# Context keys and values of two layers made two stages ahead, and two stages between layers 2 and 3 made one

**Profile.** One profiled execution on the slowest core, in us unless ns is written; L12 is line 12 of the kernel. 1 busy time (PEld: TensorE's weight loads), 2 busy tenths in 40 slices (PEclk: granted clock), 3 DMA queues, 4 the chain that ended last, 5 costly groups with the idle time before them and its releaser, 6 DMA issues. The chain is left out here.

```text
span 3153.9 us, 57659 instructions
## 1 busy us (share of the span) xinstructions
PE 2548.8 (81%) x21718; PEld 2052.0 (65%) x21720; DVE 1454.1 (46%) x2908; ACT 736.8 (23%) x1277; POOL 673.0 (21%) x1059
## 2 busy tenths in 40 slices
PE   7879997669788898999399799469348879869990
PEld 3857775335577555999388677357137768659990
DVE  3266664765455431111477455421476745531115
ACT  1133332443122210111122222012123323212220
POOL 2832221121222100122122111023111211113331
PEclk8889998889899999999699999779578979979995
DMA  8100001000200000887100200125000000069992
GB/s 311 50 28 1 0 1 32 0 0 1 75 1 0 28 1 30 320 319 284 57 0 0 95 1 0 32 78 140 27 16 0 1 4 0 22 214 328 327 304 83
DMA packets 162900, 253.03 MB, mean 80 GB/s; under 512 B 17232, under 2 KB 123888, under 8 KB 162544
## 3 DMA queue, kind: packets, MB, share of 16 engines
q1 hardware_dynamic: 153584, 230.62, 21.2%
q0 software_dynamic: 9216, 21.06, 2.5%
HBM read 220.51 MB, written 31.13 MB: 80 GB/s over the span
## 5 line engine op out<-in xcount | busy, mean ns | idle before, releaser
L3294 PE MATMUL te_pU<-te_xsT,te_wu 128*128 128x128 f32 x1952 | 236.0, 278 | 1.7 <-DMA te_wg<-in_L_ffn_gate 1.0
L3294 PEld LDWEIGHTS te_pU<-te_xsT,te_wu 128*128 128x128 f32 x1952 | 233.6, 195 | 5.5 <-issue 2.5
L3315 PE MATMUL te_pY<-te_wd,te_hT 128*128 128x256 f32 x976 | 220.8, 379 | 0.0
L3315 PEld LDWEIGHTS te_pY<-te_wd,te_hT 128*128 128x128 f32 x976 | 180.7, 190 | 22.1
L2046 PE MATMUL x_pS<-x_qT,x_kx 32*128 32x128 f32 x1536 | 164.5, 288 | 0.7 <-ACT x_mT L2197 0.7
L2041 PE MATMUL x_pS<-x_kx,x_qT 32*128 32x256 f32 x768 | 144.7, 433 | 21.0 <-ACT x_mT L2197 16.7
L2233 DVE TENSOR_REDUCE x_mx<-x_pS 128x8 f32<-128x1024 f32 x96 | 117.2, 1220 | 89.8 <-PE x_pS L2041 87.8
L2175 ACT ACTIVATE x_Pr<-x_pS 128x1024 f32<-128x1024 f32 x96 | 98.3, 1023 | 251.2 <-PE x_pS L2051 251.2
L2051 PE MATMUL x_pS<-x_mT,take 32*128 32x128 f32 x1536 | 154.6, 275 | 0.0
L1107 PE MATMUL x_pB<-early,x_xlT 128*128 128x384 f32 x384 | 137.2, 501 | 4.6 <-DVE x_qn L1334 3.0
L2046 PEld LDWEIGHTS x_pS<-x_qT,x_kx 32*128 32x128 f32 x1536 | 121.9, 190 | 1.5 <-ACT x_mT L2197 1.1
(11 more groups left out here) (610 smaller groups left out, 5837.0 us busy)
## 6 DMA issues: line engine op xcount, KB each, us to landing
te_wu<-in_L_ffn_w_upT SPq DMA_DIRECT2D x39, 1024.0 KB, 5.4
te_wd<-in_L_ffn_w_downT SPq DMA_DIRECT2D x39, 1024.0 KB, 5.5
te_wu<-in_L_ffn_up SPq DMA_DIRECT2D x22, 1024.0 KB, 5.0
te_wg<-in_L_ffn_gate SPq DMA_DIRECT2D x22, 1024.0 KB, 7.1
te_wd<-in_L_ffn_down SPq DMA_DIRECT2D x22, 1024.0 KB, 7.9
ao_got<-ys_slots SPq DMA_DIRECT2D x16, 512.0 KB, 6.3
moe_wu<-in_L_ffn_W SPq DMA_DIRECT2D x8, 1024.0 KB, 5.0
moe_wd<-in_L_ffn_W SPq DMA_DIRECT2D x8, 1024.0 KB, 8.8
```

The source lines that it names most:

```text
L3294: ins = pe.matmul(out[g][:, m, :], w[:, k, bass.ts(PER * g + m, P)], xsT[:, k, :], start=(k == 0), stop=(k == KD - 1))
L3315: ins = pe.matmul(pY[u][:, 0, :], hT[:, k, :], wd[u][:, k, :], start=(k == 0), stop=(k == KH - 1))
```

**Timings so far.**

| | us |
|---|---|
| time, median of 3 runs (lowest, highest) | 3150.45 (3149.98, 3159.14) |
| profiled execution, its own time | 3155.78 |
| its span | 3153.9 |
| PE busy, of the span | 2548.8 (81%) |
| DVE busy | 1454.1 (46%) |
| ACT busy | 736.8 (23%) |
| layer 1's last stage: its first DMA issue, last ACT copy of `XT` | 1511.02, 1551.71 |
| layer 2's cross-attention: its second slice of 70 us (1850 to 1920), PE busy | 65.69 at a granted clock of 1.00 |
| layer 3's cross-attention: 2580 to 2650, PE busy | 64.29 at a granted clock of 1.00 |
| the same: 2515 to 2580, PE busy | 45.35 of 65.00 at a granted clock of 0.73 |
| layer 2's last stage: first DMA issue, last ACT copy of `XT` | 2211.22, 2273.74 |
| penalties: first and last DVE instruction | 2275.12, 2327.74 |

**Computes.**

```python
# layers 2 and 3, cross-attention onto the context (layer 2 with a mask and its weights transposed)
q = (x @ Wq); k = (ctx @ Wk); v = (ctx @ Wv)              # 16 heads of 16
attn = softmax(einsum('bhqd,bhkd->bhqk', q, k) * SCALE)
x = layernorm(x + einsum('bhqk,bhkd->bhqd', attn, v) @ Wo + bo)
# layer 2, experts: each takes its own rows, the outputs are added by row
out = (einsum('ekf,efd->ekd', h, W2) + b2[:, None, :]) * route_vals[..., None]
x = layernorm(x + zeros.at[routes].add(out))
# layer 3, attention with penalties on the scores
g = sigmoid(x @ Wg + bg); Z_I = g; Z_J = swapaxes(g, 1, 2)
res = (1 - Z_I) * maximum(1 - Z_I - Z_J, 0) + Z_I * minimum(1 - Z_I + Z_J, 1)
scope = clip(power(s - 2, 1 - g) + 2 - abs_ij, 1e-32, 1)
scores = scores + log(maximum(res * scope, 1e-32))
```

**Change tried.** Layer 2's context keys and values are all made in layer 1's last stage (`add_outputs` of `ao1`), those of layer 3 in layer 2's last stage, by the new `ContextProducts`: PE multiplies into two alternating PSUM banks, 512 columns at a time, and ACT copies each bank to on-chip memory. The keys go behind the cross-attention's weights in the region `first`, the values to a tensor `spare` (the shared expert's output is read from it first). The weights of the cross-attentions are requested at the end of the expert stages before. `attention16` then projects only q for layers 2 and 3 and reads keys and values from memory. Layer 2's last stage and layer 3's penalties become one unrolled stage, `add_outputs_and_penalties`: the biases of all groups are laid out by 16 small DMAs instead of 4, the gates are made by ACT's Sigmoid instead of Exp, add and DVE's reciprocal, the transposed gates by small matmuls, part of the minimum by GpSimd. Of layer 2's experts, only the first one's weights are requested ahead; the second one's request is in the expert stage, and the buffers of the first serve afterwards for the loaded outputs.

```diff
@@ -74,8 +74,10 @@
         self.a3 = Weights16(self, second, "a3", wq="L3_attn_Wq", wk="L3_attn_Wk", wv="L3_attn_Wv", bq="L3_attn_bq_cols",
                             bk="L3_attn_bk_cols", bv="L3_attn_bv")
         self.pen = PenaltyWeights(self, self.a3)
+        self.keys2 = self.x2.take(KD, NB * P)
         self.x3 = Weights16(self, first, "x3", wq="L3_xattn_Wq", wk="L3_xattn_Wk", wv="L3_xattn_Wv", wo="L3_xattn_Wo",
                             bo="L3_xattn_bo")
+        self.keys3 = self.x3.take(KD, NB * P)
...
         super().__init__(core, after.region, "pen")
         self.at = after.at
         self.wgc, self.bgt, self.dist = self.take(KD), self.take(1), self.take(P)
+        self.weight = self.take(NB, P)
...
@@ -2011,6 +2019,11 @@
                         pe.wait_ge(v_copied, b)
                     pe.wait_ge(kv_staged, b + 1)
                     value().then_inc(v_ready, 1)
+                elif kv:
+                    if not first:
+                        pe.wait_ge(q_stored, b)
+                    hold(pe, core)
+                    project(pq, (wq,), core.XT, b).then_inc(q_ready, 1)
...
             def value(b, w):
-                act.wait_ge(v_ready, b + 1)
-                act.wait_ge(o_ready, b)
-                act.copy(pair_halves(V[w]), pv.rearrange("p (a i d) -> p a i d", i=PAIR, d=DH)).then_inc(v_copied, 1)
+                if kv:
+                    act.wait_ge(o_ready, b)
+                    hold(act, core)
+                    src = values_of[:, b, :]
+                else:
+                    act.wait_ge(v_ready, b + 1)
+                    act.wait_ge(o_ready, b)
+                    src = pv
+                act.copy(pair_halves(V[w]), src.rearrange("p (a i d) -> p a i d", i=PAIR, d=DH)).then_inc(v_copied, 1)
...
+                elif kv:
+                    src = keys_of[:, :, bass.ts(b, P)]
                 else:
                     dve.wait_ge(k_ready, b + 1)
                     src = pk
                 dve.wait_ge(t_ready[1], b)
+                if kv:
+                    hold(dve, core)
...
-    attention16(core, a, "x2", core.x2, bo=True, mask=(out, back), after=[lists, core.a3, core.pen])
-
-
-def l3_xattn(core, a, tables):
-    attention16(core, a, "x3", core.x3, bo=True, after=[tables])
+
+def l2_xattn(core, a, mask, lists, values):
+    attention16(core, a, "x2", core.x2, bo=True, mask=(mask.out, mask.back), after=[lists, core.a3, core.pen],
+                kv=(core.keys2, values))
+
...
-        self.wu = [sb(f"wu{i}", [P, KD, FH]) for i in range(2)]
-        self.wd = [sb(f"wd{i}", [P, KH, D]) for i in range(2)]
+        both = sb("first", [P, 2 * NB * P])
+        self.wu, self.wd = [both[:, 0:KD * FH].rearrange("p (k n) -> p k n", k=KD)], [
+            both[:, KD * FH:].rearrange("p (k n) -> p k n", k=KH)]
+        self.outputs = both[:].rearrange("p (b d) -> p b d", b=NB)
...
-        for t in range(2):
-            self.request_expert(sp, a, t, t)
+        self.request_expert(sp, a, 0, 0)
...
 
         @block.sync
         def _(sp):
+            lists.request_expert(sp, a, 1, 1)
             for t in range(2, E8):
                 sp.wait_ge(y_ready, H * (t + 1))
                 lists.request_expert(sp, a, t, t % 2)
+            for later in after:
+                later.request(sp, a)
...
+class ContextProducts:
+
+
+    def __init__(self, s, core, early, keys, values):
+        self.core, self.early, self.keys, self.values = core, early, keys, values
+        self.pkv = [s.ps(f"pkv{i}", [P, GT]) for i in range(2)]
+        self.ready, self.stored = s.sem("kv_ready"), s.sem("kv_stored")
+        self.made, self.taken = 0, 0
+
+    def free(self, pe):
+        if self.made >= 2:
+            pe.wait_ge(self.stored, self.made - 1)
+        self.made += 1
+        return self.pkv[(self.made - 1) % 2]
+
+    def make_keys(self, pe, g):
+        for m in range(KD):
+            out = self.free(pe)
+            for k in range(KD):
+                ins = pe.matmul(out[:], self.early.wk[:, k, bass.ts(m, P)], self.core.CT[:, k, bass.ts(g, GT)],
+                                start=(k == 0), stop=(k == KD - 1))
+            ins.then_inc(self.ready, 1)
+
+    def make_values(self, pe, g):
+        for b in range(G * g, G * (g + 1), 2):
+            out = self.free(pe)
+            for i in range(2):
+                for k in range(KD):
+                    ins = pe.matmul(out[:, i * D:(i + 1) * D], self.core.CT[:, k, bass.ts(b + i, P)], self.early.wv[:, k, :],
+                                    start=(k == 0), stop=(k == KD - 1))
+            ins.then_inc(self.ready, 1)
+
+    def filled(self, act):
+        self.taken += 1
+        act.wait_ge(self.ready, self.taken)
+        return self.pkv[(self.taken - 1) % 2]
+
+    def store_keys(self, act, g):
+        for m in range(KD):
+            src = self.filled(act)
+            act.copy(self.keys[:, m, bass.ts(g, GT)], src[:]).then_inc(self.stored, 1)
+
+    def store_values(self, act, g):
+        for b in range(G * g, G * (g + 1), 2):
+            src = self.filled(act)
+            act.copy(self.values[:, b:b + 2, :].rearrange("p b d -> p (b d)"), src[:]).then_inc(self.stored, 1)
...
-                    ins.then_inc(pb_ready, 1)
+            context[0].wait(pe)
+            for g in range(NG):
+                kv.make_keys(pe, g)
+            for g in range(NG):
+                kv.make_values(pe, g)
                 pe.wait_ge(xn_ready, g + 1)
                 pe.wait_ge(xT_stored, g + 1)
                 for k in range(KD):
@@ -3865,19 +3828,19 @@
         def _(act):
             if out is not None:
                 return
-            with act.Fori(0, NG) as g:
-                if b2:
-                    act.wait_ge(wT_ready, g + 1)
-                    act.copy(wT[:], pw[:]).then_inc(wT_stored, 1)
+            for g in range(NG):
+                kv.store_keys(act, g)
+            for g in range(NG):
+                act.wait_ge(shared_used, g + 1)
+                kv.store_values(act, g)
                 act.wait_ge(xT_ready, g + 2)
-                hold(act, core)
                 for k in range(KD):
                     ins = act.copy(core.XT[:, k, bass.ts(g, GT)], T[:, k, :, :].rearrange("p q t -> p (q t)"))
                 ins.then_inc(xT_stored, 1)
...
-                elif d:
+                else:
                     steps.then(dve.tensor_tensor(r[:], core.X[:, here, :], shared[:, here, :], ALU.add))
+                    dve.sem_inc(shared_used, 1)
...
+def add_outputs_and_penalties(core, a, name, W, b2, got, keys, values, weight):
+
+
+    BASE = float(np.log(P - 2.0))
+    flat = "p q t -> p (q t)"
+    with Stage(core, name) as s:
+        kv = ContextProducts(s, core, core.x3, keys, values)
+        bgt, dist, wgc = core.pen.bgt, core.pen.dist, core.pen.wgc
...
+        @block.sync
+        def _(sp):
+            for g in range(NG):
+                sp.dma_start(got[:, G * g:G * (g + 1), :],
+                             core.YS[g * GT:(g + 1) * GT].rearrange("(b p) d -> p b d", p=P)).then_inc(arrived[g], 16)
+                if g == 0:
+                    sp.wait_ge(cleared, 1)
+                    for c in range(NG):
+                        for q in range(G):
+                            at = ROWS * c + E8 * q
+                            sp.dma_start(biases[at:at + E8, q, :], a[b2]).then_inc(loaded, 16)
+            sp.wait_ge(loaded, 16 * NG * G)
+
...
+            def least(g):
+                u = g % 2
+                if g >= 2:
+                    pool.wait_ge(weight_ready, g - 1)
+                pool.wait_ge(rest_ready, g + 1)
+                pool.tensor_tensor(t2[u][:], oz[u][:], over_queries(zj[u]), ALU.add).then_inc(least_steps, 1)
+                pool.wait_ge(least_steps, 2 * g + 1)
+                pool.tensor_scalar(t2[u][:], t2[u][:], 1.0, 0.0, ALU.min, ALU.add).then_inc(least_steps, 1)
+                pool.wait_ge(least_steps, 2 * g + 2)
+                pool.tensor_tensor(t2[u][:], t2[u][:], zi[u][:], ALU.mult).then_inc(least_ready, 1)
...
+            for g in range(NG):
+                root(g)
+                if g:
+                    least(g - 1)
+                store(g)
...
+        @block.tensor
+        def _(pe):
+            pe.transpose(pw[:, 0, :], W[:].rearrange("p b e -> p (b e)"), core.ident[:]).then_inc(wT_ready, 1)
+
+            def bias(g):
+                if g:
+                    pe.wait_ge(pb_used, g)
+                at = slice(ROWS * g, ROWS * (g + 1))
+                for n in range(0, G, 2):
+                    ins = pe.matmul(pb[:, n:n + 2, :], WT[at, :], biases[at, n:n + 2, :], start=True, stop=True)
+                ins.then_inc(pb_ready, 1)
+
+            def turn_back(g):
+                pe.wait_ge(xn_ready, g + 1)
+                if g:
+                    pe.wait_ge(xT_stored, g)
+                for k in range(KD):
+                    for q in range(G):
```

(190 more changed lines are left out.)

90 lines of the change are left out of this document (58 added, 32 removed).

**Outcome.** New time over old: 0.9716, so faster.

| | before | after |
|---|---|---|
| time, median of 4 runs beside each other (lowest, highest), us | 3153.9 (3149.98, 3159.14) | 3064.77 (3063.22, 3066.26) |
| ratio | | 0.9716, 95% interval 0.9698 to 0.9735 |
| span of the profiled execution, us | 3153.9 | 3063.8 |

What follows compares the result with a forecast made beforehand. The prediction took PE to bound the two cross-attentions, with slack in the last stages; -64 + 4 - 30 = -90 us gave 3061 us, with 3044 to 3082 holding it 8 times in 10.

Steps and rivals of the forecast that it cites:

- -64 us for the two cross-attentions: Cross-attentions of layers 2 and 3: k and v leave each of 16 turns per layer, -61 to -67 us, likeliest -64.
- +4 us for layer 1's last stage: Layer 1's last stage: about 22 us of keys and first values before the first transposes, mostly covered by DVE's work; +4 us.
- -30 us for the merged stage: Layer 2's last stage and the penalties, made one: 87 us instead of 117, so -30 us.
- 2.1 us a turn: Cross-attentions: PE time spent on k and v in a turn, 3.2/3 + 3.1/3; 1.9 to 2.1 us counted as saved.
- the first sum: Merged stage: starts at about 21 us instead of 14, as 16 bias DMAs take 9 us to issue, against 2.25 for 4.
- 53 us of DVE's work and 13 of waits: Merged stage: DVE has about 4 x 8.5 + 3 x 4.4 + 6 us; waits for PE and ACT come at the end.
- the reciprocals, 3.35 us in each group: Merged stage: DVE sheds the reciprocal in each of four groups, 3.35 us each, and other steps.
- The strongest way to the other side: All moved multiplications run exposed at half clock, 2 x 63 us, outweighing both gains: 3182 us; slower was given 0.02.

**Why the prediction was right on the whole, and where it missed.**

The prediction was 3061 us, by a sum of -64 us for the two cross-attentions, +4 us for layer 1's last stage and -30 us for the merged stage. The kernel took 3064.8 us, within the range of 3044 to 3082. The direction and the mechanism were right: the cross-attentions were bound by PE, and the last stages had room. That the total came within 4 us is luck: the cross-attentions were credited with 15 us too much and the merged stage with 13 us too little, and smaller differences elsewhere, among them -4.5 and +2.4 us in stages that the change doesn't touch, nearly cancel too.

**The main cause.** The multiplications for context keys and values left stages in which PE was the limit (busy 64 to 66 of 70 us at the full clock) and went into stages in which it waited for DVE and DMA. With them put back alone, the kernel took 3112.0 us instead of 3064.8, so they are worth some 47 us, 44 of them in the two cross-attentions. Putting only the columns back into the turn, with keys and values still read from memory, brought 52 us back (3116.9 us): it was PE's columns that had bound the turn, and not the hand-overs of k, v and the staged context. The other 43 us come from layer 2's last stage and the penalties made one, 118.0 to 75.2 us: the gates made by ACT's Sigmoid, the biases loaded ahead of three of the four output loads, and the overlap that the merge allows.

**The cross-attentions: right mechanism, wrong size.** The prediction took 2.1 us a turn and 16 turns in each of two layers, -64 us. Measured were -23.6 us in layer 2 (with its mask) and -25.5 us in layer 3, -49.1 in sum. The time between exponentials shows the turn: 4.42 + 6.84 = 11.26 us before, 4.41 + 5.12 = 9.53 after in layer 3; 5.27 + 7.81 = 13.08 and 5.26 + 6.08 = 11.34 in layer 2, a little over 1.7 us in both. The 2.1 us were read from the busy time of two groups (3.2 and 3.1 us for three turns), and each such time holds the full duration of the last record, which overlaps with what comes next (four records of 256 columns: 3 x 0.216 + 0.379 = 1.03 us). What PE is really held for is the spacing. In layer 1's last stage after the change, 16 such records of 256 columns without a gap took 3.62 us, 0.216 us apart, while one record lasts 0.379 us; the same spacing by column gives 1.73 us for the k and v of a turn (4 records of 256 and 8 of 128 columns). By the Trainium skill (TensorE: Matmul & The Clock Gate, section Back-to-back issue gap) it is the gap between back-to-back matmuls that matters for sustained throughput; the trace agrees, with 0.216 us of spacing beside 0.379 us of duration. Nor does every tile save it. In layer 2, 14 of the gaps between exponentials are shorter by 1.72 us, 24 us in all, and in layer 3 13 are, with one more shorter by 1.34. The multiplications of the first two tiles fell into the opening, and there layer 2 won nothing: from the start of its cross-attention to the second exponential 26.8 us passed instead of 26.7, at a granted clock of 0.50, 0.54 and 0.83 in the first three stretches of 10 us instead of 0.50, 0.87 and 1.00.

**Layer 1's last stage: the mechanism right, the cost a little too high.** +4 us were counted because keys and first values come ahead of the first transposes. They do: the transposes start at 1526.56 where the first group's rows were ready at 1518.7, nearly 8 us later. But DVE was meanwhile busy with the second group and then waited 2.62 us for PE where it otherwise waits 1.12, and the stage took 43.8 us instead of 42.1. In five other kernels that left this stage as changed it took 42.2 or 42.3 us, so the moved work costs nothing there that can be told from how runs differ.

**The merged stage: the start was mis-sized.** -30 us were counted, -42.8 measured. The step that failed is the first sum, which was put 21 us into the stage because 16 small bias loads would be issued instead of 4. It came at 10.0 us, where before it had come at 14.5. Of the 11 us, 3.4 are the issues (5.61 us and not 9), 4.1 the landing (1.4 us after the last issue, where the four had taken 5.6), 1.1 the earlier start of the issues, and 2.6 the way from the landing to the sum (2.0 us instead of 4.6, the product itself 1.95 at the full clock instead of 3.78). The prediction overlooked the order: before, the biases stood behind all four output loads of 512 KB each, now behind one. With all four ahead again the first sum started at 15.8 us and the stage took 81.9 us. By the Trainium skill (DMA: Bandwidth & Descriptors, section Queues, rings and completion order) each DMA engine consumes the descriptors of one queue in ring order; the run with the order put back agrees with that (4.0 us from last issue to use, against 1.4). What was counted behind the first sum, 53 us of DVE's work and 13 of waits, is 66 us; measured were 63.7, from the first sum at 2197.7 to DVE's last instruction at 2261.4. The agreement is in part luck: DVE was busy 46.5 us of them and waited 17.2.

**DVE's work as what sets the merged stage's length: right for the gates.** The prediction had DVE shed the reciprocals, 3.35 us in each group. With the gates made by Exp, add and reciprocal again, the stage took 94.7 us instead of 75.2; with that and the old order of loads 101.7. So the Sigmoid on ACT gave 19.5 us, more than the 13.7 us by which it lowered DVE's busy time; the order of the loads gave 6.7, and everything else in the stage, the merge with its overlap of groups above all, 16.3, of which the single parts were not measured.

**Not foreseen: the expert stage.** From the list of rows to layer 2's first expert's first matmul it took 11.3 us instead of 7.6, because the request for the second expert's 2 MB now falls on the gather of the first expert's rows. With that request after the gather it took 7.7 us.

**The strongest way to the other side**, that the moved multiplications run exposed and at half clock, did not come about. They started at half clock, but in layer 1's last stage the distance of their weight loads fell from 0.86 to 0.43 us within 6 us. Nor were they wholly hidden: in the merged stage the first group's transposes, whose rows were ready at 2204.9, stood behind the keys of three groups and started at 2209.7. Yet DVE's first sum of the fourth group came 50.3 us after the stage's first DMA issue, and in the kernel without the multiplications 50.6, where the biases, transposes and logits ran at half clock.

**What to carry to other kernels.**

Work that depends on an input alone belongs into stages in which its engine waits, and it may even be free there when it keeps TensorE at its full clock. Count what an engine is relieved of by the spacing of its instructions, or by the difference between the marks of two turns, and not by busy time that holds pipeline latency. When loads are moved or split, look first at what stands ahead of them in their queue and what else moves data at that moment, and only then at their number.

**What the runs showed of the hardware that was not expected.**

- Less work for PE can lower its clock and cost back a part of the gain. In the merged stage the granted clock was 0.55 without the moved multiplications and 0.92 with them, for 76.2 and 75.2 us. In layer 3's cross-attention after the change the opening ran at a granted clock of 0.50 for 20 us, where it had been 0.75 and 0.76 before:

```profile
2490.00:2500.00 10.00, 7.32 (x37) 5.94 (x39) 2.52 (x3) 1.52 (x5) 2.53 (x5) 0.50 0.13 23
2500.00:2510.00 10.00, 8.99 (x84) 8.13 (x78) 3.14 (x3) 2.20 (x3) 0.00 (x0) 0.50 0.01 2
```

```profile
2554.70:2564.70 10.00, 7.65 (x41) 6.73 (x42) 1.92 (x2) 0.65 (x2) 2.04 (x6) 0.75 0.13 24
2564.70:2574.70 10.00, 8.30 (x96) 7.52 (x95) 3.14 (x3) 3.19 (x6) 1.08 (x2) 0.76 0.01 2
```

  The columns of k and v are the reason, and not the hand-overs: with the columns alone put back, keys and values still read from memory, the opening ran at 0.75 and 0.76 again, and in the four other kernels that project only q there it ran at 0.50 and 0.50 as after the change.

```profile
2515.00:2525.00 10.00, 7.76 (x43) 6.85 (x44) 2.52 (x3) 0.68 (x2) 2.52 (x5) 0.75 0.13 23
2525.00:2535.00 10.00, 8.14 (x95) 7.36 (x94) 3.14 (x3) 3.15 (x6) 0.00 (x0) 0.76 0.01 2
```

  With the multiplications wholly put back it ran at 0.75 and 1.00, and that cross-attention took 194.8 us, 4 less than the 199.1 before the change; what raised its clock further is open.

- In the merged stage the same DVE instructions take longer while GpSimd works on the tiles of the minimum: normalising a group took 1.38 us in the first group and 2.48 in the second. Of its four instructions there the first took 1.12 us instead of 0.41, the second 0.79. With the reciprocals put back on DVE, GpSimd's work fell elsewhere, and all four groups took 1.38 us.

```profile
2203.50 1.38 DVE L4089 TENSOR_SCALAR ao_xn<-ao_r,ao_mv,ao_rstd 128x256 f32<-128x256 f32 x4 [1.17 <-POOL ao_rstd L3960]
...
2218.37 1.03 POOL L3971 TENSOR_TENSOR ao_t<-ao_oz,ao_zj 128x512 f32<-128x512 f32 x1
2218.43 2.48 DVE L4089 TENSOR_SCALAR ao_xn<-ao_r,ao_mv,ao_rstd 128x256 f32<-128x256 f32 x4 [1.13 <-POOL ao_rstd L3960]
```

  The Trainium skill (SBUF — State Buffer, section SBUF: two separate sides) tells of a pair of ports that the two engines share and of which one holds the other off for a whole instruction; the trace agrees as far as it goes, as the 1.10 us more are about the 1.03 us of the GpSimd instruction beside the first of them. That the ports are the reason no run here tests.
